# A key mask of four heads a row, scores as 32x64 array pieces in two ordered halves, and a norm chain in four pieces

**Profiler page.** How to read it: one execution, slowest core, us unless ns; L and a number is a source line. 1 busy time by engine, 2 the same in 40 slices (tenths; PEclk the granted TensorE clock), 3 DMA queues, 4 the chain that set the end, 5 groups by cost and what they waited for, 6 DMA issues and landing times.

```text
span 494.1 us, 10185 instructions
## 1 busy us (share of the span) xinstructions
PE 371.6 (75%) x3462; PEld 274.1 (55%) x3462; DVE 348.9 (71%) x886; ACT 265.6 (54%) x601; POOL 304.3 (62%) x367
## 2 busy tenths in 40 slices
PE   0669797988779775879876984089999999999600
PEld 0347465755456543656564863067777777777400
DVE  2449787887979869669977586047776677776537
ACT  1438577584467643638636561045665655666334
POOL 4364658575478795779945677401777777777710
PEclk9989889797798977859959895579999999999955
DMA  4900589791000111000000112621333666751169
GB/s 118 289 20 3 211 341 366 299 391 71 12 23 25 34 37 41 17 19 23 23 23 24 33 50 100 237 77 53 92 108 130 238 222 219 253 197 53 48 223 303
DMA packets 39330, 62.33 MB, mean 126 GB/s; under 512 B 5936, under 2 KB 23344, under 8 KB 39280
## 3 DMA queue, kind: packets, MB, share of 16 engines
q1 hardware_dynamic: 32704, 51.12, 30.0%
q0 software_dynamic: 4992, 10.30, 6.2%
q10 hardware_dynamic: 1584, 0.27, 0.3%
HBM read 18.32 MB, written 31.56 MB: 101 GB/s over the span
## 4 chain that ended last, share of the span: by engine, by line
PE 42%; POOL 23%; DVE 13%; issue 13%; ACT 4%; DMA 3%; SPq 0%; POOLq 0%; DVEq 0%; ACTq 0%
POOL expert_rows L543 8%; PE ps L1199 6%; PE ps L1201 5%; PE ps L1200 5%; POOL k_mask L577 5%; PE ps L1110 4%; PE ps L1142 4%; PE ps L1236 3%; POOL token_sums L610 3%; POOL scale_in L554 2%; PE ps L1131 2%; PE ps L1224 2%; PE ps L1222 2%; PE ps L1223 2%; DVE inv_sum L967 2%
## 5 line engine op out<-in xcount | busy, mean ns | idle before, releaser
L610 POOL DMA_INDIRECT token_sums<-prob,y_at x92 | 94.6, 1028 | 60.4 <-DVE prob L1026 38.5
L577 POOL TENSOR_TENSOR k_mask<-k_st,head_mask 128x1024 f32<-128x1024 f32 x32 | 61.0, 1907 | 52.5 <-ACT k_st L682 52.3
L543 POOL DMA_INDIRECT expert_rows<-c_sb,pos x64 | 64.2, 1002 | 17.0 <-issue 16.7
L726 ACT ACTIVATE h_hi<-prob 128x512 fp32r<-128x512 f32 x62 | 38.2, 632 | 37.3 <-DVE prob L989 37.3
L719 ACT ACTIVATE probT<-ps 128x512 f32<-128x512 f32 x62 | 36.9, 599 | 30.0 <-PE ps L1201 27.0
L926 DVE TENSOR_REDUCE row_max<-ps 128x16 f32<-128x1024 f32 x32 | 39.0, 1218 | 16.8 <-PE ps L1110 16.6
L989 DVE TENSOR_TENSOR prob<-ps,probT 128x512 f32<-128x512 f32 x62 | 40.2, 684 | 13.1 <-ACT probT L719 10.2
L1103 PE MATMUL ps<-ident,norm 128*128 128x128 f32 x32 | 11.4, 356 | 50.0 <-DVE norm L891 25.7
L690 ACT ACTIVATE probT<-ps 128x512 f32<-128x512 f32 x64 | 35.5, 595 | 16.4 <-PE ps L1142 16.4
L1110 PE MATMUL ps<-k_mask,qT 64*64 64x512 f32 x256 | 43.8, 761 | 0.0
L994 DVE TENSOR_TENSOR h_lo<-prob,h_hi 128x512 fp32r<-128x512 f32 x62 | 40.5, 689 | 3.4 <-ACT h_hi L726 0.4
(11 more groups left out here) (167 smaller groups left out, 1011.6 us busy)
## 6 DMA issues: line engine op xcount, KB each, us to landing
expert_rows<-zeros SPq DMA_DIRECT2D x36, 520.0 KB, 4.9
c_sb<-expert_rows SPq DMA_DIRECT2D x23, 260.0 KB, 2.8
wbuf_hi<-w_hi SPq DMA_DIRECT2D x15, 384.0 KB, 3.1
wbuf_lo<-w_lo SPq DMA_DIRECT2D x15, 384.0 KB, 3.5
w_raw<-in_L_ffn_We_dram SPq DMA_DIRECT2D x24, 128.0 KB, 2.2
c_sb<-token_sums SPq DMA_DIRECT2D x8, 256.0 KB, 5.0
xT_lo<-token_sums SPq DMA_DIRECT2D x8, 256.0 KB, 5.2
out_dram<-x_sb SPq DMA_DIRECT2D x8, 256.0 KB, 4.8
```

The source lines that it names most:

```text
L543: pool.indirect_dma_start(out=xs, out_offset=bass.IndirectOffsetOnAxis(pos[:, k, i:i + 1], 0), in_=c_sb[:, i, :], in_offset=None).then_inc ...
L577: pool.tensor_tensor(k_mask[:, m, :, :, :], k_st[:, m, :, :].unsqueeze(2).broadcast_to(shape), head_mask[:, :].unsqueeze(1).unsqueeze(3).b ...
L610: pool.indirect_dma_start(out=ys, out_offset=bass.IndirectOffsetOnAxis(y_at[:, s, k:k + 1], 0), in_=yrows[:, s % 2, k * D:(k + 1) * D], in ...
L726: act.activation(h_hi[:, n % 2, f, :], h[:, f, :], ACT.Copy).then_inc(h_hi_done, 1)
```

**Old kernel.**

| | us |
|---|---|
| median of 3 runs | 495.66 (494.84 to 497.26) |
| the profiled execution | 495.87 |
| its span | 494.1 |
| PE busy | 371.6 (75%) |
| DVE busy | 348.9 (71%) |
| POOL busy | 304.3 (62%) |
| ACT busy | 265.6 (54%) |

**Computes.**

```python
t = layer_norm(_layernorm(x)) * ln2_g + ln2_b        # queries: normalised twice
s = layer_norm(ctx) * ln1_g + ln1_b                  # keys and values
q, k, v = t @ Wq, s @ Wk, s @ Wv                     # 16 heads of 8 numbers
attn = softmax(einsum('bqhd,bkhd->bhqk', q, k) * SCALE)
x = x + tanh(g_xattn) * (einsum('bhqk,bkhd->bqhd', attn, v).reshape(...) @ Wfc)
xn = _layernorm(x)
gates = sigmoid(xn @ Wg); vals, idx = top_k(gates, 2)       # 2 of 8 experts a token
out = (shared_expert(xn) + sum of the two experts, weighted) / 3
x = x + tanh(g_ffn) * out
```

**Change tried.** The mask takes four heads to a row instead of eight: its output is 2 x 4 x 64 = 512 numbers on each partition. The scores are then eight array pieces of 32 x 64 with 256 columns. They run in two halves of four pieces; each half uses two row groups, and both halves write the same two PSUM banks, so PE waits for the first half to be complete (`half_scored`) before it starts the second. The first half stands ahead of the norm transposes, the second behind them.

`scale_first` is cut into four parts, run in four successive steps; the power of both variances at once becomes one power at the start and one at the end. The first part waits for the statistics and for the chain before. `stats_tiles` now lists tiles ten ahead, two a step up to step 1. The first two groups of four tiles are still done in one go (ahead of the steps and in step 0).

`places` works out both positions of a token in three instructions. For this the starts of the experts' regions go into the first count (`carry`), and `steps512`, with which the totals are compared, is one table for each expert.

```diff
-    HG = HEADS // 2
+    HG = HEADS // 4
         def stats_tiles(t):
-            if t < 1:
-                return {-2: [4, 5], -1: [6], 0: [7]}.get(t, [])
-            return [t + 7] if t + 7 < NT else []
+            if t < 2:
+                return {-2: [4, 5], -1: [6, 7], 0: [8, 9], 1: [10, 11]}.get(t, [])
+            return [t + 10] if t + 10 < NT else []
...
-            def scale_first(k):
-                pool.wait_ge(aggr_done, (k + 1) * LB)
+            def scale_first(k, part):
                 o = slice(k * LB % MVS, k * LB % MVS + LB)
-                var_c_x, one = mv[:, o, :, 1], scale_in[:, o, 1]
-                pool.tensor_tensor(var_eps[:, :, :], var_c_x, eps[:, :, :], ALU.add).then_inc(scale_step, 1)
+                one = scale_in[:, o, 1]
                 at = k * SC + 1
-                pool.wait_ge(scale_step, at + 1)
-                pool.tensor_tensor(scale_in[:, o, :], var_eps[:, :, :], minus_half[:, :, :],
-                                   ALU.pow).then_inc(scale_step, 1)
...
+                if part == 0:
+                    pool.wait_ge(aggr_done, (k + 1) * LB)
+                    if k > 0:
+                        pool.wait_ge(scale_ready, k)
+                    pool.tensor_tensor(var_eps[:, :, :], mv[:, o, :, 1], eps[:, :, :], ALU.add).then_inc(scale_step, 1)
+                    pool.wait_ge(scale_step, at + 1)
+                    pool.tensor_tensor(one, var_eps[:, :, 1], minus_half[:, :, 1], ALU.pow).then_inc(scale_step, 1)
+                if part == 1:
...
+                    pool.tensor_tensor(var_x[:, :], mv[:, o, 1, 1], one, ALU.mult).then_inc(scale_step, 1)
...
+                    pool.tensor_tensor(var_x[:, :], var_x[:, :], one, ALU.mult).then_inc(scale_step, 1)
...
+                    pool.tensor_tensor(var_x[:, :], var_x[:, :], eps[:, :, 0], ALU.add).then_inc(scale_step, 1)
+                if part == 2:
...
+                    pool.tensor_tensor(rstd_b[:, :], var_x[:, :], minus_half[:, :, 0], ALU.pow).then_inc(scale_step, 1)
...
+                    pool.tensor_tensor(one, rstd_b[:, :], one, ALU.mult).then_inc(scale_step, 1)
+                if part == 3:
+                    pool.wait_ge(scale_step, at + 7)
+                    pool.tensor_tensor(scale_in[:, o, 0], var_eps[:, :, 0], minus_half[:, :, 0],
+                                       ALU.pow).then_inc(scale_ready, 1)
...
-                for i in stats_tiles(t):
-                    if i % LB == LB - 1:
-                        scale_first(i // LB)
+                if t == 0:
+                    for part in range(4):
+                        scale_first(1, part)
+                if t >= 2 and (t + 6) // LB < NT // LB:
+                    scale_first((t + 6) // LB, (t + 6) % LB)
...
                 dve.wait_ge(ranked, g + 1)
-                then(dve.tensor_tensor(at, p_rank[...], region[...], ALU.add))
-                then(dve.tensor_tensor(key, at, pick1, ALU.mult))
-                then(dve.tensor_reduce(rank[:, tiles], key, AX_X, ALU.add))
-                dve.tensor_copy(pos[:, 0, tiles], rank[:, tiles])
-                then(dve.tensor_tensor(key, at, pick2, ALU.mult))
-                then(dve.tensor_reduce(share[:, tiles], key, AX_X, ALU.add))
-                dve.tensor_copy(pos[:, 1, tiles], share[:, tiles]).then_inc(pos_ready, 1)
+                then(dve.tensor_tensor(at, p_rank[...].broadcast_to(both), picks, ALU.mult))
+                then(dve.tensor_reduce(place_of[:, :, 0:m], at, AX_X, ALU.add))
+                dve.tensor_copy(pos[:, :, tiles], place_of[:, :, 0:m]).then_inc(pos_ready, 1)
...
+                def scores(part, done):
+                    for g in range(2):
+                        for s in range(2):
+                            c = slice(CG * (2 * g + part), CG * (2 * g + part) + CG)
+                            o = slice(L * s, L * s + L)
+                            last = pe.matmul(ps[o, 2 + g, HG * L * part:HG * L * (part + 1)], qT[c, b, o],
+                                             k_mask[c, b, s, :, :].rearrange("p h k -> p (h k)"), start=True, stop=True)
+                    last.then_inc(done, 1)
+                if within(t):
+                    scores(0, half_scored)
                 if within(i):
...
                     pe.transpose(p_in[:, 0, :], norm[:, m, 0, :], ident[:, :])
                     pe.transpose(p_in[:, 1, :], norm[:, m, 1, :], ident[:, :]).then_inc(norm_turned, 1)
                 if within(t):
-                    for g in range(2):
-                        for s in range(2):
-                            c = slice(CG * g, CG * g + CG)
-                            o = slice(L * s, L * s + L)
-                            last = pe.matmul(ps[o, 2 + g, :], qT[c, b, o],
-                                             k_mask[c, b, s, :, :].rearrange("p h k -> p (h k)"), start=True, stop=True)
-                    last.then_inc(s_ready, 1)
+                    pe.wait_ge(half_scored, t + 1)
+                    scores(1, s_ready)
```

More of the change, by code:

```diff
@@ L108, in gated_attention_and_experts @@
         ident = sb("ident", [P, P])
-        head_ab = sb("head_ab", [P, 2, HG])
+        head_ab = sb("head_ab", [P, 4, HG])
         head_mask = sb("head_mask", [P, HG])
@@ L235, in gated_attention_and_experts @@
         k_masked = sem("k_masked")
+        half_scored = sem("half_scored")
         s_ready = sem("s_ready")
@@ L522, in tables @@
                     pool.memset(b[:, :], 1.0)
-                pool.memset(carry[:, 0, :], 0.0).then_inc(table_step, 1)
+                pool.iota(carry[:, 0, :], [[T // P, E]], base=0, channel_multiplier=0,
+                          allow_small_or_imprecise_dtypes=True).then_inc(table_step, 1)
                 pool.wait_ge(table_step, 2)
@@ new lines, in scale_first @@
+                if part == 1:
+                    pool.wait_ge(scale_step, at + 2)
+                    pool.tensor_tensor(var_x[:, :], mv[:, o, 1, 1], one, ALU.mult).then_inc(scale_step, 1)
+                    pool.wait_ge(scale_step, at + 3)
+                    pool.tensor_tensor(var_x[:, :], var_x[:, :], one, ALU.mult).then_inc(scale_step, 1)
+                    pool.wait_ge(scale_step, at + 4)
+                    pool.tensor_tensor(var_x[:, :], var_x[:, :], eps[:, :, 0], ALU.add).then_inc(scale_step, 1)
@@ L569, in step @@
+            SC = 7
             def step(t, b):
@@ L622, in unit @@
                     scatter_sums(n - 1)
-            scale_first(0)
+            for part in range(4):
+                scale_first(0, part)
             attention_steps(step, lambda: None, unit)
@@ L839, in places @@
                 tiles, m = slice(t0, t1), t1 - t0
-                pick1, pick2, key = (by_tile(gate_tmp[:, k, 0:m * E]) for k in (2, 3, 4))
-                at = place[:, 0:E * m].rearrange("p (e t) -> p e t", e=E)
+                both = [P, 2, m, E]
+                picks = gate_tmp[:, 2:4, 0:m * E].rearrange("p k (t e) -> p k t e", e=E)
+                at = gate_tmp[:, 0:2, 0:m * E].rearrange("p k (t e) -> p k t e", e=E)
                 dve.wait_ge(ranked, g + 1)
-                then(dve.tensor_tensor(at, p_rank[:, 0:E * m].rearrange("p (e t) -> p e t", e=E),
-                                       region[:, :].unsqueeze(2).broadcast_to([P, E, m]), ALU.add))
-                at = place[:, 0:E * m].rearrange("p (e t) -> p t e", e=E)
-                then(dve.tensor_tensor(key, at, pick1, ALU.mult))
-                then(dve.tensor_reduce(rank[:, tiles], key, AX_X, ALU.add))
-                dve.tensor_copy(pos[:, 0, tiles], rank[:, tiles])
-                then(dve.tensor_tensor(key, at, pick2, ALU.mult))
-                then(dve.tensor_reduce(share[:, tiles], key, AX_X, ALU.add))
-                dve.tensor_copy(pos[:, 1, tiles], share[:, tiles]).then_inc(pos_ready, 1)
+                then(dve.tensor_tensor(at, p_rank[:, 0:E * m].rearrange("p (e t) -> p t e", e=E).unsqueeze(1)
+                                       .broadcast_to(both), picks, ALU.mult))
+                then(dve.tensor_reduce(place_of[:, :, 0:m], at, AX_X, ALU.add))
+                dve.tensor_copy(pos[:, :, tiles], place_of[:, :, 0:m]).then_inc(pos_ready, 1)
             def shares():
@@ L866, in slot_table @@
                 then(dve.tensor_tensor(cmp_j[:, :, :], over(p_totals, [P, E, JMAX - 1], 2),
-                                       over(steps512[:, :], [P, E, JMAX - 1], 1), ALU.is_gt))
+                                       steps512[:, :, :], ALU.is_gt))
                 then(dve.tensor_reduce(n_slots[:, :], cmp_j[:, :, :], AX_X, ALU.add))
```

29 lines of the change are left out of this document (10 added, 19 removed).

**Outcome.** The kernel now needs 7.0% less time.

The changed kernel takes **461.87 us** (median of 4 runs, 458.93 to 463.84) against 496.34 of the kernel before on the same chip (4 runs): ratio 0.9303, 95% interval 0.9244 to 0.9362. Two further sets of runs beside the kernel before gave 463.25 (ratio 0.9358, 0.9308 to 0.9409) and 463.77 (0.9338, 0.9281 to 0.9396). In the last of these sets two of the six runs count as slow, and its ratio goes by the other four, whose median is 461.56. The forecast was 461, with the range 450 to 483. The profiled execution took 458.93 us, span 457.1, at a mean granted clock of 0.915 (before: 0.862).

The account below looks back on a forecast made before the run. Undisturbed steps were taken as held by the ACT and PE chain at 5.56 us, with mask-late holes at each fourth step; -1.7, -13.3, -4.5, -15.0 and -0.5 sum to -35.0, so 495.9 becomes 461, range 450 to 483.

Parts of the forecast that it names:

- Start: Start to 45.07: three shorter masks (-2.55), chain longer by about 0.45 twice (+0.9): -1.7 us (-0.5 to -3).
- t=4 to 14: Eleven attention steps: 75.47 us becomes 62.15 at 5.65 a step, -13.3 us (-5 to -15).
- slack of 0.33 for PE: Undisturbed step: L1131 waits 0.33 us for tT, the scores' slack against 0.34 us more on PE.
- The halves: Scores as eight 256-column pieces, four at a time: 0.55 us a half, against 1.09 for the four 64x64 pieces before.
- t=15 to 18: Four steps with the first routing group: 28.5 instead of 33.0 us, -4.5 (-2 to -6).
- t=19 to 30: Last twelve steps, with scatters and the second routing group: 76.1 instead of 91.05 us, -15.0 (-9 to -19).
- The drain: After 244.59, to the last scatter and beyond: not changed but for places, -0.5 us (+1 to -2).
- PE as the bound through the halves: Rival, attention steps: halves cost 0.8, shape changes 0.2 each; 27 steps at +0.5 give 475 us; chance 0.16.
- Pieces that hold DVE: Rival: each chain piece stops DVE for its whole length, 24 steps lose 1.17, 489 us; chance 0.06.
- Mask not shorter: Rival: the mask stays at 1.90 us, POOL's late steps don't shrink, about +10.5, 471 us; chance 0.05.
- holes that change owner: Rival: each step finds DVE late by 1.2 us, mean step stays 6.9, 495 us; chance 0.05.
- serial pieces: Rival: pieces of a half run one after another, step 8.4 us, 525 us; chance 0.07.

Follow-up runs that it names:

- the chain alone: Kernel before with only the norm chain in four pieces and statistics ten tiles ahead; old mask, scores and placement: 475.66 us, ratio 0.9642.
- the moved split: Kernel after with POOL's weight split of a step moved to the head of POOL's next step: 459.13 us, ratio 0.9278.
- more work on DVE: Kernel after with two spare statistics instructions a step on DVE, whose results nothing reads: 466.55 us, ratio 0.9432.
- the doubled products: Kernel after with the value products of sequence 0 made twice on PE: 461.04 us, ratio 0.9329.
- the chain seven ahead: Kernel after with the norm chain in one go and statistics seven tiles ahead, as before: 477.58 us, ratio 0.9656.

**Why the prediction was right, point by point.**

**The mechanism holds.** Each part alone takes off about half: the chain 19.2 us (494.81 - 475.66), mask and scores 17.2; together 36.4, against some 30 to 34 in three sets of the full change. So the two overlap by 2 to 6 us.

**Start, -1.7 in the profiled execution, -0.6 and -0.5 in the two others: at best as forecast.** Masks take 1046 ns in the mean of 32 (1.05 forecast); the one behind the tables starts at 31.07 (31.50 before).

**t=4 to 14, -12.6 of -13.3: the size right, the bound not.** The hole at each fourth step is gone and the clock is 1.00. But "L1131, having waited 0.33 us for tT" named ACT and PE as what holds the step, with DVE "as near". DVE's 5.63 us was the mean of a stretch in which the second norm lay beside the split once in eleven steps (0.75 us at 49.80, with L594 at 49.72) and took 0.33 or 0.34 in the others; that row was in the trace and I passed over it. In the kernel after, norm and split start together in nearly each step, the norm takes 0.43 us more, and DVE became the bound at 5.74. It is the shorter mask that brings them together. With the chain alone, POOL goes from the long mask (76.32 to 78.22) to the split without a wait, and the split starts behind the norm (DVE, then POOL):

```profile
78.36 0.34 DVE L902 TENSOR_SCALAR norm<-x_sb,mv,scale_in 128x128 f32<-128x128 f32 x1
```
```profile
79.10 0.72 POOL L602 TENSOR_TENSOR w_lo<-w_raw,w_hi 128x256 fp32r<-128x256 f32 x1
```

There the steps t=9 to 14 are 5.44 to 5.66. Moving the split gives 5.55, adding to DVE lengthens the step, adding to PE hardly does: three runs that agree. The prediction's slack of 0.33 for PE was thus not what counted.

**The chain's cure was credited to the wrong half of the edit.** The prediction argued by the length of the pieces (4.1 of 5.6 us a step on POOL). The runs show that the lead did most of it: 13.2 us by starting on statistics that are ready, and no more by the pieces than these runs can tell (0.6 to 2.5 us by the medians). What I passed over stands in the earlier trace rows: the chain's first row before had itself waited 0.76 us for DVE.

**The halves: 0.66 instead of 0.55 us.** Two take 1.32 against 1.09 of the whole before, so 256 columns cost 0.61 of 512, not half. The idle time of the weight load before the second half is 0.17, as taken from the earlier trace rows. In the first stretch neither shows in the time, since PE had room there.

**t=15 to 18, -5.0 of -4.5.** The first routing group lost only 0.28 us to POOL (L818 takes 0.50 instead of 0.22, at 109.05), not a mask's length; the step is 8.42 (8.45 forecast).

**t=19 to 30, -13.0 of -15.0 (-11.5 and -11.4 in the other two traces): the stall returned at t=23.** POOL goes without idle time for t=19 to 22 as forecast, mask to mask (137.99, 143.90, 150.35, 156.52, 162.97) in 5.91, 6.45, 6.17 and 6.45 us against 6.4. At t=23 the second routing group's DVE work meets a mask again (for the earlier trace rows; the mask's row is POOL's):

```profile
162.29 0.22 DVE L820 TENSOR_REDUCE rank<-gate_tmp 128x8 f32<-128x64 f32 x1
162.54 1.83 DVE L821 TENSOR_TENSOR gate_tmp<-gate_tmp,rank 128x64 f32<-128x64 f32 x1
164.41 0.60 DVE L835 TENSOR_SCALAR c_sb<-rank 128x8 f32<-128x8 f32 x1
```
```profile
162.97 1.05 POOL L587 TENSOR_TENSOR k_mask<-k_st,head_mask 128x512 f32<-128x512 f32 x1
```

L821 takes 1.83 where 0.22 is its length beside nothing; PE then stands 4.27 us and the next scores run at the lower level (1.12 us a half instead of 0.66). The step is 10.33, 1.9 above the forecast 8.45; t=24 and 26 lie 0.6 and 1.5 over their forecast, t=19 to 22 1.1 under in sum. With the halves in the other order the mask falls behind this group, L821 takes 0.22 and the step 7.48: a matter of where the two meet. But L821 starts 0.43 us before the mask, beside a scatter (161.99 to 162.95), so not all of its 1.83 us can be the mask's; what holds it before the mask starts is not shown.

**The drain, -4.6 of -0.5: the failed step.** "After 244.59: not changed but for places" overlooked that the mask of tile 31 still runs just ahead of it, with the rstd of tile 30 queued behind. Of before, DVE and then PE:

```profile
244.99 1.16 DVE L946 TENSOR_SCALAR c_sb<-x_sb,mv,rstd 128x128 f32<-128x128 f32 x1 [0.81 <-POOL rstd L584]
```
```profile
253.11 0.77 PE L1199 MATMUL ps<-xT_hi,w_hi 128*128 128x512 f32 x1 [1.91 <-DVE prob L932]
253.68 0.63 PE L1200 MATMUL ps<-xT_lo,w_hi 128*128 128x512 f32 x1
...
267.06 0.40 PE L1224 MATMUL ps<-h_lo,w_hi 128*128 128x512 f32 x1
```

Of after:

```profile
211.60 0.35 DVE L955 TENSOR_SCALAR c_sb<-x_sb,mv,rstd 128x128 f32<-128x128 f32 x1 [0.49 <-POOL rstd L594]
```
```profile
218.68 0.47 PE L1215 MATMUL ps<-xT_hi,w_hi 128*128 128x512 f32 x1 [1.79 <-DVE prob L941]
218.98 0.39 PE L1216 MATMUL ps<-xT_lo,w_hi 128*128 128x512 f32 x1
...
230.29 0.39 PE L1240 MATMUL ps<-h_lo,w_hi 128*128 128x512 f32 x1
```

Counted from the scores of tile 31 (244.59 and 212.28), the first expert product starts at 8.52 before and at 6.40 after; and before it meets the lower clock level (0.63 us a product, 0.39 after), so that this batch's last product starts at 22.47 against 18.01. That is 4.46 of the 4.6 us: 2.1 by the start, 2.3 by the slower batch. The first part goes with the long mask: the first product starts at 8.40 with the chain alone, and at 6.40 to 6.42 in all three traces of the kernel after (with the short mask it is also 7.75 in the kernel with the moved split and 7.35 with more work on DVE, so other things can delay it too). The clock is not the mask's alone: in one of these three the first products meet the lower level too (0.63 us a product), and the batch's last one starts at 19.3 instead of 18.0. Over the whole drain, from t=30's norm transposes to the last scatter, it is 76.2 us before and 75.0 with the chain alone, both with the long mask, and 70.5 to 73.3 in the ten traces with the short one. The placement, which the forecast named, gives nothing there. Mask and score pieces were not told apart. Behind it the scatters run at their own pace (for the earlier trace rows):

```profile
L545 POOL DMA_INDIRECT expert_rows<-c_sb,pos x64: 954/959/1449, 135.5 to 278.9; - x64
```

**The rivals.** PE as the bound through the halves (475): refuted for the first stretch by the doubled products. Pieces that hold DVE (489): the powers do not; norms beside a power keep 0.33 and 0.34 (the rows at 160.15 with the chain seven ahead, beside a power at 159.95 to 160.96). But POOL's plain passes do, and this rival's mechanism is what sets 5.74. The Trainium skill (SBUF — State Buffer, Terms, "shared port pair") has the loser blocked for a whole instruction; by that, L900's 0.77 beside the split agrees (it ends 0.09 us behind the split), the norms beside a power do not, and the measurements decide. The aggregates beside the moved split keep their 0.14 (76.55). Mask not shorter (471), holes that change owner (495) and serial pieces (525): refuted by 1046 ns, 5.74 us and 0.66 us.

**What to carry to other kernels.**

Where a small chain sits in an in-order queue ahead of something urgent, look first at what its head waits for: giving it inputs that are ready was worth 13 us here, cutting it up no more than the runs can tell. A duration holds only beside the neighbours of its row: before a step is shortened, lay POOL's passes and DVE's SBUF work side by side at the new positions and see which will meet. And follow a helper's last use into the stage behind the loop, with the clock that a hole there costs.

**What the runs showed that was not expected.**

- POOL's elementwise passes stretch only some of DVE's work: the 128x128 norm from SBUF to SBUF (0.34 to 0.77) and the 128x64 product (0.22 to 1.77), not aggregates (0.14), statistics (0.28), an operation on one number a partition (0.14) or PSUM reads (0.25). POOL's powers do not stretch the norms beside them (0.33 and 0.34).
- Scores of 256 columns in 32-row pieces cost 0.66 us a half, 0.61 of the 1.09 for 512 columns in 64-row pieces.
- A 2.51 us hole of PE at t=16 is followed by halves of 1.13 us at the lower clock level; in the same kernel, waits of 0.33 us in nearly each step of t=4 to 14 leave the granted clock at 1.00.
